# A graph layer and its quantised feed-forward on one core: rank products among others, an accumulate in ten transfers, earlier loads, filler products

## What was changed

It does six things. The ten rank products are issued one after each k step, from tile 3's k = 6 on, instead of all together behind tile 3. The accumulate of `agg_dram` onto the root rows is issued as ten transfers of one row tile each, over the tiles that follow. In the gate stage GpSimd's scratch for the normalised x moves to `X1`, and the loads of u (`load_u`) wait for the tanh and the transposes of the tile before and no more for GpSimd's subtraction; `load_z(0)` is issued sooner, and the two z buffers change places. The third u transpose pair goes ahead of `gate(1, 0)`, the fourth behind it, and ScalarE and VectorE take the first of these ahead of the fourth weight block. `keep_busy` issues 16 and 19 products whose result nobody reads, before and behind the last `transpose_n`. The first feed-forward tile is quantised in two halves of four k blocks, and TensorE starts on the first half.

```diff
...
         Rr = [T[3], T[4]]
-        Zz = [T[1], T[2]]
+        Zz = [T[2], T[1]]
         Xn = [WS[:, 0:D], WS[:, D:2 * D]]
...
         TRANSPOSE_AT = {(0, 1): 1, (1, 5): 2, (2, 3): 3, (3, 3): 4, (4, 5): 5, (5, 1): 6, (5, 5): 7, (6, 1): 8, (6, 5): 9}
+        RANK_AT = {(3, 6): 0, (3, 7): 1, **{(4 + (n - 2) // KT, (n - 2) % KT): n for n in range(2, NT)}}
         LN_GROUPS = ((0, 2), (2, 5), (5, NT))
...
                             if (n, s, m) == (5, 0, 4):
-                                sp.wait_ge(u_summed, 16)
+                                sp.wait_ge(u_summed, 16 * NT)
                                 sp.wait_ge(agg_set, NH)
...
             sp.wait_ge(ur_out, 32)
-            sp.wait_ge(tr_ready, 2 * NT + 8)
             load_z(0)
+            load_u(2)
             sp.wait_ge(th_done, 2)
             load_xd(1)
+            sp.wait_ge(tr_ready, 2 * NT + 8)
             load_z(1)
-            sp.wait_ge(r_ready, 1)
-            load_u(2)
+            load_u(3)
             for t in range(2, NT):
...
                 load_xd(t)
-                if t + 1 < NT:
-                    sp.wait_ge(r_ready, t)
-                    load_u(t + 1)
                 sp.wait_ge(y2_ready, 2 * (t - 1))
                 load_z(t)
+                if t + 2 < NT:
+                    sp.wait_ge(tr_ready, 2 * NT + 2 * (t + 1))
+                    sp.wait_ge(th_done, t + 1)
+                    load_u(t + 2)
...
             ternary = tern_dram.rearrange("(o p) c -> p o c", p=P)
-            sp.wait_ge(r_ready, NT)
+            sp.wait_ge(tr_ready, 2 * NT + 2 * NT)
+            sp.wait_ge(th_done, NT)
             sp.dma_start(tern_w[1].rearrange("p o k c -> p o (k c)"), ternary[:, 4:8, :]).then_inc(s_tern, 16)
...
-            def ranks():
-
-                w2 = 2 * EC
-                pe.wait_ge(s_const, 7)
-                pe.wait_ge(oh_tile, 1)
-                for q in range(NT // 2):
-                    for n, tri, m in ((2 * q, ones_b, P), (2 * q + 1, low_tri, EP)):
-                        if n >= 2:
-                            pe.wait_ge(rank_used, n - 1)
-                        pe.matmul(ab[n % 2][0:m, 0:w2], tri[:, 0:m], oh_t[:, q * w2:(q + 1) * w2], start=True, stop=True
-                                  ).then_inc(rank_ready, 1)
+            def rank(n):
+
+                w2, q = 2 * EC, n // 2
+                tri, m = ((ones_b, P), (low_tri, EP))[n % 2]
+                if n == 0:
+                    pe.wait_ge(s_const, 7)
+                    pe.wait_ge(oh_tile, 1)
+                if n >= 2:
+                    pe.wait_ge(rank_used, n - 1)
+                pe.matmul(ab[n % 2][0:m, 0:w2], tri[:, 0:m], oh_t[:, q * w2:(q + 1) * w2], start=True, stop=True
+                          ).then_inc(rank_ready, 1)
...
                                     transpose_tile(XA[t], 2 * t, t)
-                            if n == 0 and (s, m) == (1, 3):
-                                ranks()
+                                if n == 0 and s == 1 and (m, k) in RANK_AT:
+                                    rank(RANK_AT[m, k])
                             if n == 1 and s == 1 and m < KT:
...
             pe.wait_ge(ul2_in, 32)
-            for t in (2, 3):
-                transpose_u(t)
-            for t, j in ((1, 0), (0, 1), (1, 1)):
-                gate(t, j)
+            transpose_u(2)
+            gate(1, 0)
+            transpose_u(3)
+            gate(0, 1)
+            gate(1, 1)
             def transpose_n(t):
...
                 gate(t, 1)
-            for t in (NT - 2, NT - 1):
-                transpose_n(t)
+            def keep_busy(count):
+
+                for _ in range(count):
+                    pe.matmul(tb[0][:, :], w_hi[:, 0, 0, 0:P], w_hi[:, 0, 1, :], start=True, stop=True)
+
+            transpose_n(NT - 2)
+            keep_busy(16)
+            transpose_n(NT - 1)
+            keep_busy(19)
...
                 n = nr(t)
-                pe.wait_ge(qt_done, t + 1)
+                if t > 0:
+                    pe.wait_ge(qt_done, t + 2)
                 for j in range(NH):
...
                     for k in range(KT):
+                        if t == 0 and j == 0 and k % 4 == 0:
+                            pe.wait_ge(qt_done, k // 4 + 1)
                         ins = pe.matmul(fb[2 * (t % 2) + j][0:n, :], qT[t % 4][:, k, 0:n], tern_w[j][:, :, k, :],
...
             act.wait_ge(y_ready, 20 * NT)
-            for k in range(STG):
+            for k in range(STG - 1):
                 w_split_hi(16 * (20 * 2 + k // STG + 1), 1, k)
-            for t in (2, 3):
-                for h in range(2):
-                    tr_half(2 * NT + 2 * t + h, t, h)
+            for h in range(2):
+                tr_half(2 * NT + 4 + h, 2, h)
+            w_split_hi(16 * (20 * 2 + 1), 1, STG - 1)
+            for h in range(2):
+                tr_half(2 * NT + 6 + h, 3, h)
             for k in range(STG, KT):
...
                 n = nr(t)
-                act.wait_ge(qf_ready, t + 1)
-                if t >= 4:
-                    act.wait_ge(f_ready, 2 * (t - 3))
-                act.activation(qT[t % 4][:, :, 0:n], Qf[t % 2].rearrange("p (k c) -> p k c", k=KT)[:, :, 0:n], ACT.Identity,
-                               bias=neg_magic).then_inc(qt_done, 1)
+                for h in range(2 if t == 0 else 1):
+                    ks = slice(4 * h, 4 * h + 4) if t == 0 else slice(0, KT)
+                    act.wait_ge(qf_ready, h + 1 if t == 0 else t + 2)
+                    if t >= 4:
+                        act.wait_ge(f_ready, 2 * (t - 3))
+                    act.activation(qT[t % 4][:, ks, 0:n], Qf[t % 2].rearrange("p (k c) -> p k c", k=KT)[:, ks, 0:n], ACT.Identity,
+                                   bias=neg_magic).then_inc(qt_done, 1)
...
                 lo_half(dve, 2 * NT + 2 * t, t)
-            for k in range(STG):
+            for k in range(STG - 1):
                 last_split(k)
-            for t in (2, 3):
-                lo_half(dve, 2 * NT + 2 * t, t)
+            lo_half(dve, 2 * NT + 4, 2)
+            last_split(STG - 1)
+            lo_half(dve, 2 * NT + 6, 3)
             for k in range(STG, KT):
...
                     if t >= 2:
-                        dve.wait_ge(qt_done, t - 1)
-                    done(dve.tensor_scalar(q, XnT[t], qinv, 127.0, ALU.mult, ALU.min))
-                    dve.tensor_scalar(q, q, -127.0, MAGIC, ALU.max, ALU.add).then_inc(qf_ready, 1)
+                        dve.wait_ge(qt_done, t)
+                    for h in range(2 if t == 0 else 1):
+                        ks = slice(4 * h, 4 * h + 4) if t == 0 else slice(0, KT)
+                        done(dve.tensor_scalar(q[:, ks, :], XnT[t][:, ks, :], qinv, 127.0, ALU.mult, ALU.min))
+                        dve.tensor_scalar(q[:, ks, :], q[:, ks, :], -127.0, MAGIC, ALU.max, ALU.add).then_inc(qf_ready, 1)
                 if t >= 2:
...
                                 pool.wait_ge(y_stored[q], 16 * ROOT_R * NT // 2)
-                            pool.dma_start(rz_dram[0:N, :], agg_dram[0:N, :], accum_op=ALU.add, max_dma_last_dim=4 * H
+                        if (n, s) == (4, 1) and m >= 2 or (n, s) == (5, 0) and m < 2:
+                            t = (m - 2) % NT
+                            pool.dma_start(rows(rz_dram, t), rows(agg_dram, t), accum_op=ALU.add, max_dma_last_dim=4 * H
                                            ).then_inc(u_summed, 16)
...
                 s, n = t % 2, nr(t)
-                a, xx, r, z, b = (q[0:n, :] for q in (A[s], Xx[s], Rr[s], Zz[s], EV))
+                a, xx, r, z, b = (q[0:n, :] for q in (X1, Xx[s], Rr[s], Zz[s], EV))
                 if t == 0:
...
                 pool.wait_ge(x_in[s], 16 * (t // 2 + 1))
-                pool.wait_ge(th_done, t + 1)
-                if t >= 4:
-                    pool.wait_ge(tr_ready, 2 * NT + 2 * (t + 1))
+                pool.wait_ge(th_done, max(t, 1) + 1)
                 pool.tensor_scalar(a, xx, mv[0:n, t, 1:2], nmean[0:n, t:t + 1], ALU.mult, ALU.add).then_inc(xl2_ready, 1)
```

## The program it belongs to

```python
x0 = layernorm(x)
u = x0 @ root + bias
for r in range(8):                                  # relations
    mask = (edge_type == r)
    sums = segment_sum(x0[src] * mask[:, None], dst, num_segments=N)
    cnt = segment_sum(mask, dst, num_segments=N)
    u = u + (sums / maximum(cnt, 1)[:, None]) @ weight[r]
z = concatenate([u, x0], axis=1) @ w_gate + b_gate
x1 = x + tanh(u) * z + x0 * (1 - z)
xn = layernorm(x1) * gamma + beta
s = max(abs(xn)) / 127                              # one scale for the whole tensor
xq = round(clip(xn / s, -127, 127)) * s
out = x1 + xq @ ternary(ffn_weight).T
```

## Where the time went without the edit

| What | Value |
|---|---|
| Time, median of 3 | 1562.66 us (1561.8 to 1564.09) |
| The profiled execution's own time | 1563.04 us |
| Its span in the profile | 1561.3 us |
| TensorE busy | 1502.3 us (96%) |
| VectorE busy | 991.2 us (63%) |
| GpSimd busy | 754.8 us (48%) |
| ScalarE busy | 559.4 us (36%) |
| TensorE's share of the chain that ended last | 85% |
| Longest wait of TensorE for a gathered message's low part (`msg_lo`) | 6.9 us |
| Its wait for VectorE's `xt_lo` between the first and second u transpose after the last unit began | 3.9 us |
| Its wait ahead of the last tile's `transpose_n` | 4.4 us |

### Its profile

One profiled execution on the slowest core, in us unless ns is written; L12 is line 12 of the kernel. 1 busy time (PEld: TensorE's weight loads), 2 busy tenths in 40 slices (PEclk: granted clock), 3 DMA queues, 4 the chain that ended last, 5 costly groups with the idle time before them and its releaser, 6 DMA issues.

```text
span 1561.3 us, 21842 instructions
## 1 busy us (share of the span) xinstructions
PE 1502.3 (96%) x6780; PEld 1181.7 (76%) x6780; DVE 991.2 (63%) x1776; ACT 559.4 (36%) x907; POOL 754.8 (48%) x677
## 2 busy tenths in 40 slices
PE   6999999999999999999999999999979999978978
PEld 5877877777777778787787877878757878757854
DVE  6466904984885365555345556538868888556886
ACT  3311222111111233433233433325534555436652
POOL 3223312222322577777547777626646656066630
PEclk9999999999999999999999999999999999988989
DMA  6343532222212555555545655657786777653313
GB/s 219 108 154 105 171 115 91 82 67 72 82 65 80 155 168 177 162 181 159 157 139 162 177 162 164 173 178 239 227 207 166 220 229 225 193 177 122 116 64 132
DMA packets 106102, 235.78 MB, mean 151 GB/s; under 512 B 20525, under 2 KB 22180, under 8 KB 105994
## 3 DMA queue, kind: packets, MB, share of 16 engines
q0 software_dynamic: 38368, 107.06, 25.0%
q1 hardware_dynamic: 67626, 127.41, 23.9%
HBM read 173.32 MB, written 63.64 MB: 152 GB/s over the span
## 4 chain that ended last, share of the span: by engine, by line
PE 85%; DVE 4%; DMA 4%; issue 3%; POOL 2%; ACT 1%; DVEq 0%; SPq 0%; POOLq 0%; ACTq 0%
PE yb L505 23%; PE yb L507 22%; PE yb L506 22%; PE ab L486 3%; PE ab L487 2%; PE perm_b L496 2%; PE yb L619 1%; DMA w_stage<-in_weights 1%; PE cnt_b L486 1%; PE perm_b L486 1%; PE cnt_b L487 1%; PE perm_b L487 1%; PE ab L619 1%; DMA gath<-y_dram,idx_all 1%; DMA agg<-in_ffn_weight 1%
## 5 line engine op out<-in xcount | busy, mean ns | idle before, releaser
L505 PE MATMUL yb<-w_hi,xt_hi 128*128 128x512 f32 (+1 forms) x1680 | 668.7, 398 | 2.2 <-DVE xt_lo L333 2.2
L507 PE MATMUL yb<-w_hi,xt_lo 128*128 128x512 f32 (+1 forms) x1680 | 663.2, 395 | 0.0
L506 PE MATMUL yb<-w_lo,xt_hi 128*128 128x512 f32 (+1 forms) x1680 | 662.3, 394 | 0.0
L505 PEld LDWEIGHTS yb<-w_hi,xt_hi 128*128 128x128 f32 (+1 forms) x1680 | 313.3, 186 | 78.2 <-DVE xt_lo L333 3.4
L507 PEld LDWEIGHTS yb<-w_hi,xt_lo 128*128 128x128 f32 (+1 forms) x1680 | 312.7, 186 | 77.6
L506 PEld LDWEIGHTS yb<-w_lo,xt_hi 128*128 128x128 f32 (+1 forms) x1680 | 313.2, 186 | 75.2
L649 ACT ACTIVATE evict<-yb 128x512 f32<-128x512 f32 (+1 forms) x190 | 113.2, 596 | 691.0 <-PE yb L507 691.0
L1233 POOL DMA_INDIRECT gath<-y_dram,idx_all x264 | 263.5, 998 | 146.2 <-DVE msg_lo L993 65.7
L1197 POOL TENSOR_TENSOR w_lo<-w_stage,w_hi 128x512 fp32r<-128x512 f32 x64 | 106.8, 1668 | 322.4 <-ACT w_hi L633 308.2
L1230 POOL DMA_INDIRECT w_slot<-inv_dram,idx_all x176 | 177.0, 1006 | 92.5 <-issue 40.5
L993 DVE SCALAR_TENSOR_TENSOR msg_lo<-gath,w_slot,msg_hi 128x512 fp32r<-128x512 f32 x132 | 99.2, 751 | 142.1 <-ACT msg_hi L701 141.1
(11 more groups left out here) (245 smaller groups left out, 1590.2 us busy)
## 6 DMA issues: line engine op xcount, KB each, us to landing
w_stage<-in_weights SPq DMA_DIRECT2D x174, 256.0 KB, 3.6
y_dram<-evict SPq DMA_DIRECT2D x144, 256.0 KB
agg<-in_ffn_weight POOLq DMA_DIRECT2D x16, 512.0 KB, 4.4
rz_dram<-evict SPq DMA_DIRECT2D x27, 256.0 KB
agg<-in_x SPq DMA_DIRECT2D x9, 512.0 KB, 5.0
agg<-rz_dram SPq DMA_DIRECT2D x9, 512.0 KB, 3.4
gath<-y_dram,idx_all POOLq DMA_INDIRECT x264, 3.9
gath<-in_x SPq DMA_DIRECT2D x8, 512.0 KB, 5.1
```

Source lines behind the costliest of these rows:

```text
L505: pe.matmul(o, xh, w_hi[:, s, k, :], start=k == 0, stop=False)
L506: pe.matmul(o, xh, w_lo[:, s, k, :], start=False, stop=False)
L507: return pe.matmul(o, xl, w_hi[:, s, k, :], start=False, stop=k == KT - 1)
```

## A guess before measuring

TensorE was taken to bound the kernel, except in four short holes. Gains of 4.5 (ranks), 9 (accumulate), 5 (gate) and 3 us (feed-forward) sum to 21.5 us, giving 1541 us, range 1533 to 1547 us.

## On the chip

Change in run time: -1.3%.

The changed kernel takes 1542.12 us (median of four runs, 1540.24 to 1543.18); the kernel before, in runs beside it, 1562.23 us (1559.7 to 1564.09). The ratio is 0.9872 with a 95% interval of 0.9857 to 0.9888, a gain of 20.1 us. It lies inside the predicted range, 1.1 us above the predicted time. The profiled execution took 1542.52 us, its span is 1540.8 us.

A forecast was written before the change was run, and what follows sets the result against it.

The forecast's parts named there:

- four holes in its work: TensorE's four short holes, at ranks, accumulate, gate and feed-forward; behind each the granted clock is lower for a while.
- Accumulate: Around the accumulate, 11.6 us lost, 6.9 us in one message wait; ten pieces fit between gathers, gaining 9 us.
- The rival: Ten transfers delay gathers beyond their run-ahead: 2.8 us per piece, 28 us in all, about 1567 us; slower had chance 0.02.
- Ranks: Around the rank products, 4.8 us lost to waits and clock; spread out, they gain 4.5 us.
- Gate stage: Gate stage: tile 4's u loads sooner, taking 5 us off an 11.9 us wait; the clock still falls.
- The first: Early u transposes: the 3.9 us wait goes but hardly pays; TensorE waits instead for the bank VectorE frees.
- The second: Tile 4's u load, issued at 1405.9, can go when the tanh ends at 1400.6 and land near 1404.6.
- Feed-forward: Feed-forward start: halves bring it about 1.2 us sooner, fillers hold the clock for another 1.8 us; 3 us taken.

## Review

### Why the prediction was right

The main cause of the gain of 20.1 us, and 9.0 us of it, is the accumulate: issued as ten transfers over ten tiles, it no longer stands as one 18.4 us block ahead of the gathers. The six gathers behind it took 13.4 to 17.0 us to land, and 3.6 to 5.2 us behind the first piece; the stage fell from 83.2 to 74.2 us. The rest, by the stages of the traces, is the spread rank products (4.6 us), the earlier load in the gate stage (4.2 us) and the start of the feed-forward (2.8 us). The prediction named TensorE as the bound and four holes in its work, and gave each a term; all four terms are there, and their sum of 21.5 us stands against 20.1 us.

- **Accumulate: predicted 9 us, measured 9.0 us in its stage.** The loss was one wait of 6.9 us and work at the lower clock behind it. With one transfer put back alone the wait returned (7.4 us) and the kernel took 1549.83 us; with ten transfers issued together at the old place it took 1553.32 us. So the spread counts, not the size of a piece. The rival, that each piece would hold up the gathers behind it and cost 2.8 us, did not come true: behind the first pieces they landed in up to 5.2 us instead of some 3.5 us, and TensorE had room for that. A trace of it is there. The last two pieces took 8.5 and 7.6 us, a wait of 1.6 us for a message follows them, and the stage behind is 2.2 us longer than with one transfer. So the whole part is worth less than its stage, 5.9 us by the ratios and 7.7 us by the times.
- **Ranks: predicted 4.5 us, measured 4.6 us up to the next mark, but the size was partly luck.** The prediction let each rank product cost 0.233 us of TensorE, like the others. Put between k steps, one lengthens its step from 0.70 to about 0.83 us, so it costs 0.13 us, and the stretch gained 26 products in 15 us, near 6 us. The changed kernel's profiled execution had reached the ranks about 1.3 us later than the kernel before, 0.9 us of it by a longer wait at the very start (13.3 instead of 12.4 us), and that covered the difference. With the ranks together again the kernel took 1547.29 us and came to the next mark 3.9 us later.
- **Gate stage: predicted 5 us, measured 4.2 us.** The prediction had two steps. The first, that removing the 3.9 us wait at the early u transposes would hardly pay, as the bank for the third tile's gate comes free no sooner, held: it came free 41.1 us behind the end of the messages (39.7 us before), a wait of 6.6 us for it took the old one's place, and with the old order put back alone the kernel took 1541.86 us, no more than with the new one. The second, that the load of tile 4's u would follow the tanh and be used near 4 us later, held as well: with the old loads alone back, TensorE's wait for it was 10.8 instead of 5.2 us and the kernel took 1548.46 us. The term was 0.8 us too large, because the tanh itself came later in the stage: it starts 49.2 us behind the end of the messages (1338.5 to 1387.7), against 47.8 us before (1351.7 to 1399.5), while the load then took 3.5 instead of 4.0 us to use.
- **Feed-forward: predicted 3 us, measured 2.8 us.** The halves brought its first product 1.0 us forward (predicted 1.2 us), the kept clock 1.8 us (predicted 1.8 us). Without the fillers, and with the halves, the first product came just as early, but the first eight took 3.57 instead of 1.89 us and the kernel 1543.83 us. No run put the halves back alone.

Taken back one at a time, the accumulate as one transfer, the rank products together, the loads as before and no fillers lose 7.7, 5.2, 6.3 and 1.7 us by the times, and 5.9, 5.2, 5.2 and 1.9 us by the ratios; with the 1.0 us of the halves that is 21.9 or 19.2 us, around the measured 20.1 us. Each loss is uncertain by some 3 us; the stages of the traces say where it arose.

What stays open: what makes VectorE's first long addition of the gate stage (3.3 to 3.4 us) start later with the new order of transposes (36.6 and 37.1 us behind the end of the messages, 35.5 and 36.2 us with the old order), and the stage 1.2 us longer than it was when only the loads are the old ones; how much of the loss with ten transfers issued together is GpSimd's issuing; and a second wait for a message, some 51 us behind the last root add, which is 1.5 to 1.8 us in three of the eight kernels run (the one before among them) and at most 0.3 us in the others, whether the pieces are spread or not.

### What to carry to other kernels

A large transfer among the gathers that feed a pipeline costs what their run-ahead can't cover; spread its pieces over the consumer's steps, for here cutting it without spreading it gained nothing. Before a wait is removed, look for the next thing that the waiting engine will need and what that depends on: a wait whose successor is not moved only changes place. A long wait costs twice, once as idle time and once as slow work behind it, so small independent products between steps, or fillers in a gap that can't be closed, can be worth their issue (here 4.6 and 1.8 us).

### What the runs showed of the hardware

- A wait of 3.8 us was enough for TensorE to come back at the lower level: behind it four 128 x 128 transposes took 1.12 us, where they take 0.60 us at the upper one. Behind the fillers' gaps of 0.7 and 1.2 us, and behind a wait of 1.6 us for a message, it did not fall. In the Trainium skill's words ("TensorE: Matmul & The Clock Gate", section "What's actually happening"), "the default state is throttled, and activity releases the throttle"; the pair of runs with and without fillers agrees, since products whose result nobody reads were enough to keep the clock (3.57 against 1.89 us for the same eight products).
- VectorE's addition of the scaled x (`add_x`, 128 x 1024 floats) took 1.28 us as a rule, and 3.34 us where GpSimd ran its own elementwise work beside it (3.40 us in the kernel before). That one sits on the chain to the 6.6 us wait. The Trainium skill ("SBUF — State Buffer", section "Terms") says that VectorE and GpSimd take a shared port pair in turn, each for a whole instruction; the durations fit that: it started 0.1 us behind a GpSimd operation of 2.34 us and ended 1.1 us behind that operation's end. But no run here took GpSimd's work away to show it.
- The accumulate moved 2500 KB in 18.4 us as one transfer, and 256 KB in about 5.0 us as a piece; the last two spread pieces took 8.5 and 7.6 us. The ten pieces issued together took 5.5 to 13.8 us each and kept GpSimd busy for 8.9 us.
- A gather that landed in about 3.5 us took 17.0 us when it was issued just behind the one transfer, and 5.2 us behind the first piece.
